# One field of each tile fetched row by row by SyncE, in place of a fifth field looked up on TensorE

**Profile.** How to read it: one execution, slowest core, us unless ns; L and a number is a source line. 1 busy time by engine, 2 the same in 40 slices (tenths; PEclk the granted TensorE clock), 3 DMA queues, 4 the chain that set the end, 5 groups by cost and what they waited for, 6 DMA issues and landing times.

```text
span 588.5 us, 29291 instructions
## 1 busy us (share of the span) xinstructions
PE 534.4 (91%) x13555; PEld 495.3 (84%) x13555; DVE 293.4 (50%) x945; ACT 161.2 (27%) x324; POOL 423.2 (72%) x440
## 2 busy tenths in 40 slices
PE   0356999999999999999999999998999999999996
PEld 0346888999999998999899898988989998899885
DVE  3768564463636545463745446364454635451222
ACT  3364123232222222222222222221222222221221
POOL 6878777777777777777777777777777777777700
PEclk9998999999999999999999999999999999999998
DMA  8994434343343434343343434344343433333300
GB/s 208 271 280 134 132 105 128 109 125 112 106 130 109 132 105 130 111 128 106 110 126 109 130 104 132 106 112 127 107 128 111 130 106 109 108 105 110 109 5 3
DMA packets 29742, 71.29 MB, mean 121 GB/s; under 512 B 10049, under 2 KB 10449, under 8 KB 29621
## 3 DMA queue, kind: packets, MB, share of 16 engines
q0 software_dynamic: 20784, 56.78, 34.2%
q1 hardware_dynamic: 8837, 12.64, 7.5%
HBM read 69.38 MB, written 0.01 MB: 118 GB/s over the span
## 4 chain that ended last, share of the span: by engine, by line
PE 66%; POOL 15%; DMA 9%; issue 6%; DVE 4%; ACT 1%; SPq 0%; POOLq 0%
PE ring_ps L378 24%; POOL rows L347 15%; PE dots_ps L398 14%; PE ring_ps L365 14%; DMA rows<-in_table,ids_all 8%; PE feat_ps L419 8%; PE hid_ps L431 3%; DVE one_hot L508 1%; DVE turned L515 1%; PE feat_ps L410 1%; DVE squares L529 1%; DVE parts L518 1%; PE ring_ps L449 0%; PE dots_ps L449 0%; DVE turned L499 0%
## 5 line engine op out<-in xcount | busy, mean ns | idle before, releaser
L347 POOL DMA_INDIRECT rows<-in_table,ids_all x433 | 422.4, 975 | 133.8 <-issue 120.4
L378 PE MATMUL ring_ps<-one_hot,parts 125*128 125x128 bf16 x3792 | 227.7, 221 | 6.7 <-DVE turned L499 6.7
L378 PEld LDWEIGHTS ring_ps<-one_hot,parts 125*128 125x128 bf16 x3792 | 221.0, 99 | 8.5 <-issue 7.6
L499 DVE COPY turned<-ring_ps 128x128 f32<-128x128 f32 (+2 forms) x207 | 108.7, 531 | 188.6 <-PE ring_ps L365 105.2
L499 ACT COPY turned<-ring_ps 128x128 f32<-128x128 f32 (+2 forms) x207 | 107.6, 522 | 336.3 <-PE ring_ps L365 184.2
L365 PE MATMUL ring_ps<-ident,rows 128*128 128x128 f32 x866 | 125.0, 286 | 39.1 <-DMA rows<-in_table,ids_all 38.5
L508 DVE TENSOR_SCALAR one_hot<-hot_ids,row_no 125x128 bf16<-125x128 int32 (+1 forms) x600 | 128.1, 299 | 61.5 <-PE ring_ps L378 61.5
L365 PEld LDWEIGHTS ring_ps<-ident,rows 128*128 128x128 f32 x866 | 95.7, 144 | 47.9 <-DMA rows<-in_table,ids_all 27.9
L398 PEld LDWEIGHTS dots_ps<-turned 128*32 128x32 f32 x8192 | 91.4, 110 | 25.9 <-issue 11.7
L398 PE MATMUL dots_ps<-turned 128*32 128x32 f32 x8192 | 110.5, 200 | 2.5 <-ACT turned L499 1.2
L419 PE MATMUL feat_ps<-feats,w_sb 128*128 128x128 f32 x480 | 60.5, 279 | 0.0
(11 more groups left out here) (34 smaller groups left out, 64.6 us busy)
## 6 DMA issues: line engine op xcount, KB each, us to landing
rows<-in_table,ids_all POOLq DMA_INDIRECT x433
hot_ids<-in_ids SPq DMA_DIRECT2D x16, 320.0 KB, 4.0
turned<-in_table SPq DMA_DIRECT2D x5, 896.0 KB
w_sb<-in_W_top SPq DMA_DIRECT2D x1, 1024.0 KB
turned<-in_table SPq DMA_DIRECT2D x5, 104.0 KB
w_sb<-in_W_top SPq DMA_DIRECT2D x1, 512.0 KB
ids_all<-in_ids SPq DMA_DIRECT2D x1, 240.0 KB, 13.3
dense_sb<-in_dense_ctx SPq DMA_DIRECT2D x1, 128.0 KB, 19.6
```

Source lines behind the costliest of these rows:

```text
L347: pool.indirect_dma_start(rows[n % ROWS][:, a, :], None, table, bass.IndirectOffsetOnAxis(ap=ids_all[:, t, f:f + 1], axis=0),).then_inc(ro ...
L378: last = pe.matmul(ring_ps[use % RING][:, c, 0, :], parts[:, x, h, v, c * P:(c + 1) * P], one_hot[:, v, h, :], start=(v == 0 and x == 0), ...
L499: copy(turned[t % 2][:, c, samples, slots[0]:slots[-1] + 1], ring_ps[use % RING][:, c, 0:len(slots) // fields_in, :].rearrange("p a (f s) ...
```

**Old kernel.**

| what | value |
|---|---|
| time, median of 3 (lowest, highest) | 590.68 us (588.98, 593.0) |
| profiled execution: its own time, its span | 590.6 us, 588.5 us |
| TensorE (PE) busy, weight load (PEld) busy | 534.4 us (91%), 495.3 us (84%) |
| POOL busy | 423.2 us (72%) |
| DVE busy, ACT busy | 293.4 us (50%), 161.2 us (27%) |
| DMA queue of POOL's gathers, of SP's transfers | 34.2%, 7.5% of 16 engines |
| mean granted TensorE clock | 0.994 of full speed |

**Reference program.**

```python
e = jnp.stack([tbl_0[ids[:, 0]], ..., tbl_31[ids[:, 31]]], axis=1)      # 2048 x 32 x 256
dots = jnp.einsum('bnd,bmd->bnm', e, e)
z = dots[:, iu, ju]                                                      # pairs i < j: 496
h = jnp.concatenate([z, dense_ctx], axis=1)                              # 512
h = jnp.maximum(h @ W_top1 + b_top1, 0.0)                                # 512
h = jnp.maximum(h @ W_top2 + b_top2, 0.0)                                # 256
y = h @ W_top3
```

**Change tried.** Four fields are looked up in every tile; unit `l4` goes. Of the other 28 fields POOL gathers 27 in each tile but the last, where it gathers all 28. The one left over, the last slot, is fetched by SP in tiles 0 to 14: it loads 16 ids at a time into registers and starts a DMA of one row (1 KB) for each of the 128 samples. The row buffers of this field are two, and SP fills one again when TensorE has transposed the last unit of the tile two before. Unit `c7` transposes the fetched field with its own and so waits for SP.

```diff
-HOT = 5
+HOT = 4
+LAST_HOT = 4
...
-SPLIT_AFTER = [("c", 0), ("c", 2), ("c", 4), ("c", 5)]
+SPLIT_AFTER = [("c", 0), ("c", 2), ("c", 4)]
...
+SINGLE = 1
+AT_A_TIME = 16
...
 def hots(t, n_tiles):
-    return HOT - 1 if t == n_tiles - 1 else HOT
+    return LAST_HOT if t == n_tiles - 1 else HOT
+
+def singles(t, n_tiles):
+    return 0 if t == n_tiles - 1 else SINGLE
...
-        order = "c0 c1 c2 c3 c4 l0 c5 l1 c6 l2 c7 l3 l4"
+        order = "c0 c1 c2 c3 c4 l0 c5 l1 c6 l2 c7 l3"
...
-                 "c6 l3 d7 c7 l4")
+                 "c6 l3 d7 c7")
...
-    n = n_fields - h
+    n = n_fields - h - singles(t, n_tiles)
...
+        single_rows = [sb(f"single_rows{u}", [P, SINGLE, D]) for u in range(2)]
+        single_ids = sb("single_ids", [TILES, SINGLE, P], I32)
...
+            def fetch_singles(t):
+                if t > 1:
+                    sp.wait_ge(ring_ready, DC * (use_no[t - 2, "c", UNITS - 1] + 1))
+                for f in range(SINGLE):
+                    first, count = sum(table_rows[:fields[N - SINGLE + f]]), table_rows[fields[N - SINGLE + f]]
+                    of_field = table[first:first + count, :]
+                    for p in range(0, P, AT_A_TIME):
+                        _, row_of = nc.values_load_multi_w_load_instructions(
+                            single_ids[t:t + 1, f, p:p + AT_A_TIME], engines=[mybir.EngineType.SP], min_val=0, max_val=count - 1,
+                            skip_runtime_bounds_check_because="an id is a row of its table")
+                        for a in range(AT_A_TIME):
+                            sp.dma_start(single_rows[t % 2][p + a:p + a + 1, f, :], of_field[bass.ds(row_of[a], 1), :]
+                                         ).then_inc(singles_landed[t % 2], 16)
...
+            sp.dma_start(single_ids[:], ids_single).then_inc(single_ids_landed, 16)
...
             sp.dma_start(w3_sb[:], w3.rearrange("n a -> a n").to_broadcast([P, H2])).then_inc(ends_landed, 16)
+            sp.wait_ge(single_ids_landed, 16)
             for t in range(TILES):
+                if singles(t, TILES):
+                    fetch_singles(t)
                 if t + 2 < TILES:
                     sp.wait_ge(one_hot_made, max(made_by(t, h) for h in range(hots(t, TILES))))
                     load_hot_ids(t + 2)
...
             def turn(t, k):
...
+                come = [rows[n % ROWS][:, a, :] for a in range(len(slots))]
+                if k == UNITS - 1 and singles(t, TILES):
+                    pe.wait_ge(singles_landed[t % 2], 16 * P * SINGLE * (t // 2 + 1))
+                    come += [single_rows[t % 2][:, f, :] for f in range(SINGLE)]
                 for c in range(DC):
                     ring_free(use, c)
-                    for a in range(len(slots)):
-                        last = pe.transpose(ring_ps[use % RING][:, c, a, :], rows[n % ROWS][:, a, c * P:(c + 1) * P], ident[:])
+                    for a, field in enumerate(come):
+                        last = pe.transpose(ring_ps[use % RING][:, c, a, :], field[:, c * P:(c + 1) * P], ident[:])
                     last.then_inc(ring_ready, 1)
...
             elif t < TILES - 1:
                 samples, slots, fields_in = slice(0, P), units_of[t][k], 1
+                if k == UNITS - 1:
+                    slots = range(slots[0], N)
```

More of the change, by code:

```diff
@@ L28 @@
 HIDDEN = 512
+SINGLE = 1
+AT_A_TIME = 16
 def hots(t, n_tiles):
-    return HOT - 1 if t == n_tiles - 1 else HOT
+    return LAST_HOT if t == n_tiles - 1 else HOT
+def singles(t, n_tiles):
+    return 0 if t == n_tiles - 1 else SINGLE
 def schedule(t, n_tiles):
     if t == 0:
-        order = "c0 c1 c2 c3 c4 l0 c5 l1 c6 l2 c7 l3 l4"
+        order = "c0 c1 c2 c3 c4 l0 c5 l1 c6 l2 c7 l3"
     elif t == 1:
-        order = "d0 c0 d1 l0 d2 c1 d3 l1 d4 c2 d5 c3 l2 d6 c4 l3 d7 c5 c6 l4 c7"
+        order = "d0 c0 d1 l0 d2 c1 d3 l1 d4 c2 d5 c3 l2 d6 c4 l3 d7 c5 c6 c7"
     elif t < n_tiles - 1:
         order = ("c0 d0 f l0 c1 d1 1.0 1.1 d2 c2 l1 d3 c3 1.2 1.3 d4 c4 l2 d5 c5 2.0 2.1 d6 "
-                 "c6 l3 d7 c7 l4")
+                 "c6 l3 d7 c7")
     elif t == n_tiles - 1:
@@ L118, in lay_out_ids @@
     looked_up = of_tile[:, :, :HOT].transpose(0, 2, 1).reshape(-1, P)
-    return np.ascontiguousarray(np.concatenate([gathered, looked_up]), dtype=np.int32)
+    single = of_tile[:, :, len(fields) - SINGLE:].transpose(2, 0, 1).reshape(-1, P)
+    return np.ascontiguousarray(np.concatenate([gathered, looked_up, single]), dtype=np.int32)
 def first_rows(_, table_rows, fields):
@@ L127, in first_rows @@
     last = begin.copy()
-    last[:, HOT - 1:] = in_quarters(begin[:, HOT - 1:])
+    last[:, LAST_HOT:] = in_quarters(begin[:, LAST_HOT:])
     return np.concatenate([begin, last]).astype(np.int32)
@@ L158, in dlrm_tower @@
     cold_no = {unit: n for n, unit in enumerate(cold)}
-    assert all(max(map(len, of_tile)) <= FG and of_tile[-1][-1] == N - 1 for of_tile in units_of)
+    assert all(max(map(len, of_tile)) <= FG and of_tile[-1][-1] == N - 1 - singles(t, TILES) for t, of_tile in enumerate(units_of))
     assert sorted(uses) == sorted([(t, "c", k) for t, k in cold]
@@ L242, in dlrm_tower @@
         rows_landed = [sem(f"rows_landed{r}") for r in range(ROWS)]
+        single_ids_landed = sem("single_ids_landed")
+        singles_landed = [sem(f"singles_landed{u}") for u in range(2)]
         ring_ready = sem("ring_ready")
@@ L287, in dlrm_tower @@
         ids_cold = ids[0:n_rows, :].rearrange("(p a) b -> p (a b)", p=P).rearrange("p (t f) -> p t f", f=N)
-        ids_hot = ids[n_rows:, :].rearrange("(t h) s -> t (h s)", h=HOT)
+        ids_hot = ids[n_rows:n_rows + TILES * HOT, :].rearrange("(t h) s -> t (h s)", h=HOT)
+        ids_single = ids[n_rows + TILES * HOT:, :].rearrange("(f t) s -> t f s", f=SINGLE)
         @block.sync
```

**Predicted.** The prediction took SP's stream of 1920 one-row DMAs as the bound: 39 us before it, 864 us of issues and 58 us behind gave about 960 us; 96 us of register work made about 1050 us, range 760 to 1350.

**Outcome.** New time over old: 1.8189, so slower.

| | before | after |
|---|---|---|
| time, median of 4 runs | 590.3 us (588.98 to 593.0) | 1074.12 us (1073.46 to 1075.61) |
| ratio (95% interval) | | 1.8189 (1.8121 to 1.8258) |
| span of the profiled execution | 588.5 us | 1072.6 us |
| busy: PE, POOL | 534.4, 423.2 us | 523.4, 419.9 us |
| mean granted TensorE clock | 0.994 | 0.752 |

The kernel became slower by 483.8 us, while the two engines that had set its pace did a little less work than before. Both now stand still for more than half the span. The slices of the page of after show it (busy tenths in 40 slices), and under them the groups of the page that answer to the earlier trace rows.

The account below looks back on a forecast made before the run.

Parts of the forecast that it names:

- POOL sets the pace before, so sparing TensorE a look-up gains little: Before the change: POOL's 27 gathers take 34.7 us a tile, so little of TensorE's saving can reach the end.
- the relief: TensorE, 15 tiles: 48 matmuls (2.9 us) less two transposes (0.3 us) saves about 2.6 us a tile, 39 us in all.
- SP's tile takes longer than POOL's 34.7 us, so SP sets the period and two buffers don't help: SP's row stream: 58 us a tile at 0.45 us a row against POOL's 34.7, so SP never gets ahead.
- 0.45 us for the issue and 0.05 us for loads and address sums: SP's cost for each of 1920 rows: issues 864 us in all, register loads and address sums another 96 us.
- 39 us before the stream and 58 behind it: Ends of SP's stream: it begins at about 39 us; the last tile with the towers takes some 58 us behind it.
- If a row cost 0.25 us, nothing of SP's would show, about 583 us: Strongest opposing case: an SP issue under 0.25 us fits a tile's rows within POOL's 34.7 us; only TensorE's lighter last tiles show.

**Why the prediction was right.**

The forecast was 1050 us (760 to 1350) by SP becoming the bound; the kernel took 1074.12 us, for 590.3 before. The main cause is SP's stream of one-row DMAs: 1920 of them at 0.50 us each keep SP at work without a wait from 33.0 to 1011.5 us, 65.35 us for each of 15 tiles, and the last unit of each of these tiles can't be transposed before its rows are there. With one DMA of 128 rows in place of a tile's 128 DMAs, and all else of the change left in, the kernel took 585.78 us.

- *POOL sets the pace before, so sparing TensorE a look-up gains little.* Right, though the relief, put at 2.6 us a tile and 39 us in all, was too large: with one DMA of 128 rows a tile TensorE's busy time was 506.9 us in place of 534.4, 27.5 us less; the transposes of gathered rows alone took 133.0 us in place of 125.0. Nearly all of the 27.5 turned into waiting, since TensorE's wait for gathered rows grew from 38.5 to 63.8 us; the kernel gained 4 us, and POOL's 433 gathers, with the same 133.8 us between them, took 419.5 us in place of 422.4.
- *SP's tile takes longer than POOL's 34.7 us, so SP sets the period and two buffers don't help.* Right, and shown from both sides: with half of the rows fetched one by one (33.7 us a tile) the kernel took 598.25 us, with 128 rows from fixed addresses, without register work (38.7 us), 678.76, with the change's own (65.35 us) 1074.12. From 38.7 to 65.35 us each microsecond of SP's tile is paid 15 times (26.7 us a tile, 395 us); at 33.7 some 8 us are left.
- *0.45 us for the issue and 0.05 us for loads and address sums.* The sum was right, 0.50 against 8.03 / 16 = 0.50 us for a batch of 16, but by luck: its two terms were each mis-sized by 0.15 us, one up and one down. The issue alone is 0.30 us: with fixed rows in place of ids, the same DMAs started every 0.30 us. The issues that were read in the trace of before, 0.36 to 0.43 us, were of transfers over many rows; a single row took 225 ns in the DMA instruction, where 128 rows in one DMA took 432. The register work was put at 0.05 us as a bare estimate and is 0.20: a load of 16 ids takes 1.24 us (0.08 a row), and register instructions with the gaps around them make the other 0.12. So of the 484 us lost, the register work is 395 (1074.1 - 678.8), and the issuing of the DMAs with the stream's late start the other 89, if taken in this order; the split rests on a single run with fixed addresses. Had the issue alone been dear, leaving out the ids would have changed little.
- *39 us before the stream and 58 behind it.* 33.0 and 61.1: SP loaded one table less ahead of its first row. Together 94 for 97. A tile of 65.35 us is 1.1 us more than eight batches of 8.03, some 17 us in all that the forecast had no term for: between two tiles SP issues the load of ids of the looked-up fields (0.37 us), and in the first 150 us pauses of 0.33 to 0.42 us stand between rows about every 21 us. What these pauses are stays open.
- *If a row cost 0.25 us, nothing of SP's would show, about 583 us.* Not tried at that cost. The nearest runs bear it out only in part: with no stream at all it was 585.78 us, but with half of the rows fetched one by one, 33.7 us a tile and under POOL's 34.7, the kernel was still 1.6% slower than before. The forecast compared rates alone; this stream starts 32 us late, gains 1.0 us a tile on POOL's, and its last rows were still waited for (2.45 us).

The load of 1.24 us for 16 ids is 78 ns for each register. The Trainium skill (Runtime: NRT & Kernel Launch, Instruction fetch mechanics) states about 200 ns for each register loaded from HBM; the ids here lie in SBUF, and the measurement is what decides for this case.

**What to carry to other kernels.**

An engine that looks idle is not free capacity until its cost for one item is multiplied out and set against the period of the engine that sets the pace: here 128 x 0.50 us against 34.7. Where each small DMA takes its address from a loaded id, count the load, the register instructions and the gaps, which were 0.20 of 0.50 us, and remember that a stream which only just keeps pace makes up little of a late start: 1.0 us a tile here. And a saving on an engine that merely runs level with the bound can turn into waiting: 27.5 us of TensorE's busy time were worth at most 4.

**What was not expected of the hardware.**

A one-row DMA costs SP less than one over many rows of the same table: 225 ns against a median of 432 for 128 rows in one DMA and 487 for 64. With fixed addresses the one-row instruction took 252 ns, so the variant without register work has the slightly longer DMA instruction and yet the shorter period. And where TensorE stands idle for 33 us in each tile, its granted clock over the whole span is 0.752 in place of 0.994 and its transposes take 318 ns in place of 286; this cost little, as it waited anyway: behind SP's last row the change took 61.1 us to the end, the run with fixed addresses, at a mean clock of 0.898, 60, and the run with half of the rows, at 0.963, 57.6.
